# Half of the first pair's running maximum spread by TensorE, its weight conversions rearranged, and identity products in the front

**Trace summary.** The page is one execution under the profiler, slowest core; times in us unless marked ns, Lnnn a source line. Parts: engine busy times, 40 slices in busy tenths (PEclk is TensorE's granted clock), DMA queues, the critical chain, the costliest instruction groups (busy, mean ns, idle before and its releaser), DMA issues.

```text
span 1194.9 us, 33196 instructions
## 1 busy us (share of the span) xinstructions
PE 1098.6 (92%) x12496; PEld 811.8 (68%) x12496; DVE 1011.3 (85%) x2018; ACT 815.8 (68%) x1816; POOL 316.0 (26%) x231
## 2 busy tenths in 40 slices
PE   2239999999999999999999999999999999999997
PEld 1126777777777777777777776767777676767764
DVE  5787988889898988989898898989889898988754
ACT  3658676767768767775867777586777768677442
POOL 2323231412323231232323123232313223221200
PEclk9999999999999999999999999999999999999999
DMA  6832040312104030310303131030303103020000
GB/s 230 302 94 85 19 143 20 113 46 91 50 18 140 18 123 35 105 36 18 140 18 123 35 106 44 17 132 18 123 35 106 53 22 119 0 90 19 1 19 18
DMA packets 42773, 87.41 MB, mean 73 GB/s; under 512 B 6256, under 2 KB 15088, under 8 KB 42096
## 3 DMA queue, kind: packets, MB, share of 16 engines
q1 hardware_dynamic: 42736, 86.91, 21.4%
HBM read 78.25 MB, written 8.65 MB: 73 GB/s over the span
## 4 chain that ended last, share of the span: by engine, by line
PE 50%; DVE 28%; issue 10%; ACT 8%; DMA 2%; POOL 1%; SPq 0%; DVEq 0%; ACTq 0%; POOLq 0%
PE hid L900 23%; PE y L900 16%; PE u_lora L900 4%; PE ring L900 4%; DVE hid L593 3%; DVE hid L595 3%; ACT gv_h L446 2%; ACT hid L424 2%; PE gates_av L900 2%; DVE x L667 2%; DVE uc L659 2%; DVE st L648 2%; DVE qT_l L856 2%; DVE gv_l L605 2%; DVE gv_l L602 2%
## 5 line engine op out<-in xcount | busy, mean ns | idle before, releaser
L900 PE MATMUL hid<-xT_h,w_h 128*128 128x256 f16 x1024 | 280.0, 273 | 2.6 <-ACT hid L424 0.9
L900 PE MATMUL hid<-xT_h,w_l 128*128 128x256 f16 x1024 | 279.6, 273 | 0.0
L900 PE MATMUL hid<-xT_l,w_h 128*128 128x256 f16 x1024 | 279.6, 273 | 0.0
L424 ACT ACTIVATE hid<-hid,b1s 128x256 f32<-128x256 f32 x512 | 205.9, 475 | 65.2 <-DVE gv_l L605 39.6
L900 PE MATMUL y<-w_l,gv_h 128*128 128x512 f16 x512 | 194.0, 379 | 0.0
L900 PE MATMUL y<-w_h,gv_h 128*128 128x512 f16 x512 | 194.0, 379 | 0.0
L900 PE MATMUL u_lora<-a,gv_h 128*128 128x128 f16 x1024 | 150.5, 220 | 11.5 <-DVE xoo L759 6.7
L466 ACT ACTIVATE decay<-decay,acol 128x128 f32<-128x128 f32 x512 | 154.3, 386 | 6.4 <-DMA decay<-mscr 6.2
L444 ACT ACTIVATE gv_h<-hid 128x512 f16<-128x512 f32 x128 | 80.1, 625 | 109.5 <-DVE hid L593 109.4
L900 PE MATMUL y<-w_h,gv_l 128*128 128x512 f16 x512 | 149.2, 380 | 0.0
L404 POOL TENSOR_TENSOR st<-st,mhalf 128x16 f32<-128x16 f32 x32 | 102.4, 3199 | 158.8 <-DVE st L650 158.8
(11 more groups left out here) (187 smaller groups left out, 2426.1 us busy)
## 6 DMA issues: line engine op xcount, KB each, us to landing
decay<-mscr SPq DMA_DIRECT2D x64, 512.0 KB, 5.5
xin<-in_x SPq DMA_DIRECT2D x16, 512.0 KB, 3.4
kin<-in_ctx_T SPq DMA_DIRECT2D x16, 512.0 KB, 8.7
vin<-in_ctx_tok SPq DMA_DIRECT2D x16, 512.0 KB, 3.4
xres<-in_x SPq DMA_DIRECT2D x16, 512.0 KB, 8.0
out<-xoo SPq DMA_DIRECT2D x16, 512.0 KB, 2.8
hid<-in_w1t SPq DMA_DIRECT2D x2, 1024.0 KB, 10.0
xoo<-in_w2t SPq DMA_DIRECT2D x2, 1024.0 KB, 10.1
```

What stands on the lines that cost most here:

```text
L424: act.activation(hid[:, int(second), i % 2, k * T:(k + 1) * T], H[i % 2][:, k * T:(k + 1) * T], ACT.Gelu_apprx_tanh, bias=b1s[:, 2 * i + k ...
L900: return pe.matmul(out_, l, r, start=start, stop=stop, skip_group_check=True)
```

**Starting point.**

| what | before |
|---|---|
| median of 3 runs | 1197.13 us (1196.6 to 1199.78) |
| the profiled execution | 1196.63 us, its span 1194.9 us |
| TensorE, VectorE, ScalarE busy, share of the span | 92%, 85%, 68% |
| TensorE, VectorE, ScalarE busy, 0 to 80 us | 19.37, 54.43, 40.15 us |
| TensorE busy, 160 to 230 us | 68.49 us of 70 |
| TensorE busy, 90 to 100 us and 100 to 110 us | 8.12, 9.38 us |
| DMA share, 30 to 40 us and 40 to 50 us | 1.02, 1.03 |
| granted TensorE clock, all windows | 1.00 |

**Reference program.**

```python
x = x + tanh(g_xattn) * mlstm(layernorm(x), ctx, ctx)
x = x + tanh(g_ffn) * ffn(layernorm(x))
# mlstm, for each of 16 heads (32 wide)
D = exp(log_D - max_log_D)                   # log_D: causal, from the gates
C = (q @ k.T / sqrt(32)) * D
n = maximum(abs(C.sum(-1)), exp(-max_log_D))
h = (C / (n + EPS)) @ v                      # then a layernorm for each head
# ffn: two experts k of 8 for each token, F = 2048, LoRA rank 8
h = gelu(x @ W1.T + b1 + (x @ A1[k]) @ B1[k] * 2)
y = h @ W2.T + b2 + (h @ A2[k]) @ B2[k] * 2
res = sum over k of w[k] * y
```

**Modification.** M of pair 0 for its first sixteen rows is made in PSUM by sixteen TensorE products of a row of the identity with M (`m_rows`), and the exponentials read it there; DMAs spread the other two units of pair 0 only. For pair 0 the conversion of job 2 stands between the exponentials of units 0 and 1, and units 2 and 3 follow at step 3. The jobs are cut and ordered anew: W1 in quarters of its columns, the small weights as job 1. Eight jobs are converted ahead of body 0 and two (the last two quarters of W2) in its steps 0 and 1; TensorE waits for them at steps 6 and 7. The second x and the first residual are loaded earlier. TensorE does 10 and 28 products of the identity with itself, 512 columns each, ahead of the gates of pairs 0 and 1; their result is not used.

```diff
+        def up(q):
+            n = FF // 4
+            src = w1t[:, q * n:(q + 1) * n].rearrange("(c p) f -> p c f", p=P)
+            return [(src, 0, P, 0, FF)], [(0, FF, WS, [w[:, :, q * n:(q + 1) * n] for w in w1])]
+
+        def down(c):
             n = FC // 4
             src = w2t[c * n * P:(c + 1) * n * P, :].rearrange("(k p) d -> p k d", p=P)
-            jobs.append(([(src, 0, P, 0, n * D)],
-                         [(0, n * D, WS, [w[:, c * n:(c + 1) * n, :].rearrange("p k d -> p (k d)") for w in w2])]))
+            return ([(src, 0, P, 0, n * D)],
+                    [(0, n * D, WS, [w[:, c * n:(c + 1) * n, :].rearrange("p k d -> p (k d)") for w in w2])])
...
+        small = ([(a2t.rearrange("(k p) r -> p k r", p=P), 0, P, 0, o1),
+                  (a1r.rearrange("(c p) r -> p c r", p=P), 0, P, o1, o2),
+                  (b2lo, 0, R64, o2, o2 + D), (b2lo, R64, P, o2, o2 + D)],
+                 [(0, o1, WS, [a2[:, :, i, :] for i in range(2)]),
...
+        lora_b = ([(b1lo, 0, R64, 0, FF), (b1lo, R64, P, 0, FF)], [(0, FF, WS * LORA, [w[:, :] for w in b1w])])
+        jobs = [up(0), small, up(1), lora_b, down(0), up(2), down(1), up(3), down(2), down(3)]
+        place = [0, 1, 2, 0, 1, 2, 0, 1, 2, 1]
         parts = [len(job[1]) for job in jobs]
 
-        WSLOT = {(-2, 7): (0, 1, 2), (-1, 0): (3,), (-1, 1): (4,), (-1, 3): (5,), (-1, 4): (6,), (-1, 5): (7,),
-                 (-1, 6): (8,), (-1, 7): (9,)}
+        def ready(j):
+            return sum(parts[:j + 1])
+
+        WSLOT = {(-2, 7): (0, 1), (-1, 0): (2,), (-1, 3): (3,), (-1, 4): (4,), (-1, 5): (5,), (-1, 6): (6,), (-1, 7): (7,),
+                 (0, 0): (8,), (0, 1): (9,)}
...
+        def m_psum(j, h):
+            bank = (Y, H)[j % 2][h // 4]
+            return bank[:, (h % 4) * P:(h % 4 + 1) * P]
...
-                for j in range(4):
+                for j in range(4) if past(n - 1) else (2, 3):
...
                     load(0)
                     weights(0)
+                    weights(1)
+                    load_x(1)
                     sp.dma_start(lnsg[:, :], lnscale.partition_broadcast(P)).then_inc(ld_c.sem, 16)
                     sp.dma_start(b2g[:, :], b2.partition_broadcast(P)).then_inc(ld_c.sem, 16)
                     sp.dma_start(brb[:, 0, :], br.partition_broadcast(P)).then_inc(ld_c.sem, 16)
                     sp.dma_start(brb[:, 1, :], br.partition_broadcast(P)).then_inc(ld_c.sem, 16)
                     sp.dma_start(b1s[:, :], b1c).then_inc(ld_c.sem, 16)
-                    weights(1)
                     weights(2)
                     return
...
                     spread_m(0)
+                    sp.dma_start(xres[:, :, :], x_d[0]).then_inc(ld_r.sem, 16)
                     weights(3)
-                    load_x(1)
-                    sp.dma_start(xres[:, :, :], x_d[0]).then_inc(ld_r.sem, 16)
-                    weights(4)
                     load(1)
-                    for j in range(5, len(jobs)):
+                    for j in (4, 5, 6, 7, 8):
...
+                if isinstance(t, int) and t == 0:
+                    weights(9)
...
+                    by_pe = isinstance(m, int) and m == 0 and j < 2
+                    if by_pe:
+                        act.wait_ge(mb_p.sem, j + 1)
+                    else:
+                        act.wait_ge(m_bc[j].sem, m_bc[j].at(m - 1 if j < 2 else m, 16))
                     if j == 0:
                         act.wait_ge(mx_d.sem, mx_d.at(m, 4))
                     for h in hs:
                         d = unit(j)[:, h, :]
-                        last = act.activation(d, d, ACT.Exp, bias=acol[:, 8 * j + h:8 * j + h + 1], scale=-1.0)
+                        src = m_psum(j, h) if by_pe else d
+                        last = act.activation(d, src, ACT.Exp, bias=acol[:, 8 * j + h:8 * j + h + 1], scale=-1.0)
...
-                            decays(m, ((0, range(8)), (1, range(8)), (2, range(4))))
+                            decays(m, ((0, range(8)),))
+                            if not past(m - 1):
+                                weights(2)
+                            decays(m, ((1, range(8)),))
+                        if ok(m) and past(m - 1):
+                            decays(m, ((2, range(4)),))
...
+                    if i == 3 and ok(m) and not past(m - 1):
+                        decays(m, ((2, range(8)),))
+                        c_high(m, 2)
+                        decays(m, ((3, range(8)),))
...
+                        if isinstance(t, int) and t == 0:
+                            dve.wait_ge(w_lo.sem, ready(9))
...
+                        if isinstance(p, int) and p == 1:
+                            dve.wait_ge(mb_p.sem, 2)
...
+            def warm(t, ahead):
+
+                if isinstance(t, int):
+                    for _ in range(ahead.get(t, 0)):
+                        mm(Y[0][:, :].rearrange("p (a b) -> p a b", b=P), identh[:, :],
+                           identh[:, :].unsqueeze(1).to_broadcast([P, 4, P]), True, True)
...
-                if isinstance(t, int) and t == 0:
-                    pe.wait_ge(w_hi.sem, sum(parts[:-1]))
-                    pe.wait_ge(w_lo.sem, sum(parts[:-1]))
                 for i in range(NS):
+                    if isinstance(t, int) and t == 0 and i in (0, 7):
+                        need = {0: 7, 7: 9}[i]
+                        pe.wait_ge(w_hi.sem, ready(need))
+                        pe.wait_ge(w_lo.sem, ready(need))
+                    if isinstance(t, int) and t == -1 and i == 0:
+                        m_rows(0)
+                        m_rows(1)
...
+                        if isinstance(t, int) and t == 0 and i == 6:
+                            pe.wait_ge(w_hi.sem, ready(8))
+                            pe.wait_ge(w_lo.sem, ready(8))
...
+                            warm(t, {-2: 10, -1: 28})
...
+            def m_rows(j):
+
+                pe.wait_ge(mx_d.sem, mx_d.at(0, 2))
+                for h in range(8):
+                    row = ident[0:HB, 8 * j + h:8 * j + h + 1].to_broadcast([HB, P])
+                    last = mm(m_psum(j, h), row, MT[:, :], True, True)
+                last.then_inc(mb_p.sem, 1)
```

More of the change, by code:

```diff
@@ L164, in flamingo_kernel @@
         m_wr, st_o = cnt("m_wr", 16), cnt("st_o", 16)
+        mb_p = cnt("mb_p", 0)
         m_bc = [cnt(f"m_bc{j}", 16) for j in range(4)]
@@ L212, in flamingo_kernel @@
         o1 = FC * R64
         o2 = o1 + DC * AC
[L214 to L219, removed]
@@ L220, in flamingo_kernel @@
-        jobs.append(([(b1lo, 0, R64, 0, FF), (b1lo, R64, P, 0, FF)], [(0, FF, WS * LORA, [w[:, :] for w in b1w])]))
+        small = ([(a2t.rearrange("(k p) r -> p k r", p=P), 0, P, 0, o1),
+                  (a1r.rearrange("(c p) r -> p c r", p=P), 0, P, o1, o2),
+                  (b2lo, 0, R64, o2, o2 + D), (b2lo, R64, P, o2, o2 + D)],
+                 [(0, o1, WS, [a2[:, :, i, :] for i in range(2)]),
+                  (o1, o2, WS, [w[:, :, :].rearrange("p k r -> p (k r)") for w in a1]),
+                  (o2, o2 + D, WS * LORA, [w[:, :] for w in b2w])])
@@ L226, in staged @@
+        WSLOT = {(-2, 7): (0, 1), (-1, 0): (2,), (-1, 3): (3,), (-1, 4): (4,), (-1, 5): (5,), (-1, 6): (6,), (-1, 7): (7,),
+                 (0, 0): (8,), (0, 1): (9,)}
         def staged(j, c0, c1_, dst):
-            v = stage[j % SB][:, c0:c1_]
+            v = stage[place[j]][:, c0:c1_]
             return v if len(dst[0].shape) == 2 else v.rearrange("p (k r) -> p k r", r=dst[0].shape[2])
@@ L266, in weights @@
             def weights(j):
-                if j >= SB:
-                    sp.wait_ge(w_hi.sem, sum(parts[:j - SB + 1]))
-                    sp.wait_ge(w_lo.sem, sum(parts[:j - SB + 1]))
+                if place[j] in place[:j]:
+                    prior = max(i for i in range(j) if place[i] == place[j])
+                    sp.wait_ge(w_hi.sem, ready(prior))
+                    sp.wait_ge(w_lo.sem, ready(prior))
                 for src, p0, p1, c0, c1_ in jobs[j][0]:
-                    dst = stage[j % SB][p0:p1, c0:c1_]
+                    dst = stage[place[j]][p0:p1, c0:c1_]
                     if len(src.shape) == 3:
                         dst = dst.rearrange("p (a b) -> p a b", b=src.shape[2])
-                    sp.dma_start(dst, src).then_inc(ld_w[j % SB].sem, 16)
+                    sp.dma_start(dst, src).then_inc(ld_w[place[j]].sem, 16)
             def spread_m(n):
@@ L460, in decays @@
                 for j, hs in js:
-                    act.wait_ge(m_bc[j].sem, m_bc[j].at(m, 16))
+                    by_pe = isinstance(m, int) and m == 0 and j < 2
[3 more added lines that the diff above has]
+                        act.wait_ge(m_bc[j].sem, m_bc[j].at(m - 1 if j < 2 else m, 16))
                     if j == 0:
@@ L480, in weights @@
             def weights(j):
-                act.wait_ge(ld_w[j % SB].sem, 16 * sum(len(jobs[i][0]) for i in range(j % SB, j + 1, SB)))
```

(14 more changed lines are left out.)

**After the run.** The edit saved 0.62% of the run time.

| what | before | after |
|---|---|---|
| median of 4 runs | 1197.2 us (1196.6 to 1199.78) | 1190.44 us (1188.56 to 1190.97) |
| ratio to before, 95% interval | | 0.9938 (0.9924 to 0.9951) |
| span of the profiled execution | 1194.9 us | 1189.2 us |
| router of pair 0 starts on VectorE | 89.67 us | 80.21 us |
| first weighting of body 0 on VectorE | 100.60 us | 94.69 us |

What follows compares the result with a forecast made beforehand. TensorE was taken as the limit from body 0 on, so only the start of pair 0's feed-forward, less body 0's cost, counted. Terms: -9.6 + 4.5 - 1.0 = -6.1 us, giving 1191 us, range 1186 to 1195.5 us.

Steps and rivals of the forecast that it cites:

- The front: Ahead of body 0: first `Ct` 12.8 us earlier, less 3.2 us at step 3, so body 0 starts 9.6 us earlier.
- a longer step 3: Behind the first `Ct`: exponentials of units 2 and 3, 4.8 us, stand between the splits, costing an estimated 3.2 us.
- What body 0 gives back: Two conversions between body 0's first gelus: about 3 us, then 1 to 2 us more, +4.5 us, not won back by TensorE.
- this term: Identity products fill idle time; body 0's first 48 products at 0.115 us instead of 0.135 us would give 1 us.
- the way to the other side: Front gains only 5 us, body 0's conversions cost 8.4 us in sequence: about 1200.5 us; chance of slower 0.07.

**Why the prediction was right.**

The forecast was 1191 us from 1197; 1190.44 us was measured. The main cause of the gain is M of pair 0 by TensorE. With M spread by DMA, all other parts of the change in place and TensorE's program at the same length, the kernel took 1196.84 us, ratio 0.9993 (0.9984 to 1.0002) to the kernel before; with TensorE it takes 1190.44 us. ScalarE's exponentials start at 25.87 instead of 31.97 us, and these 6.1 us go through to `Ct` (34.12 against 40.26 us) and to the router of pair 0 (80.21 against 86.33 us). Of the 6.1 us only 2.8 are against the kernel before, whose exponentials started at 28.70 us; the other 3.3 are what the DMA route lost in the new order of the loads, where the 16 KB write of M takes 6.1 us instead of 2.2. That this comes from the loads in flight (DMA share 0.85 instead of 0.07 in 20 to 25 us) was not tried alone; it isn't the early x mainly, since with x late the write still takes 5.1 us (21.50 to 26.64 us). So the parts don't add up. With M by TensorE and the second x late (issued 2.4 us later than before) the kernel took 1202.82 us, since VectorE, which takes the statistics of x ahead of `Ct`, stood 15.35 us; with the early x and M by DMA nothing was gained. Each gain is real only when the other wait is gone.

**The front sets the gain, and its size.** The forecast said that the feed-forward of pair 0 would start 9.6 us earlier. The router came at 80.21 instead of 89.67 us: 9.46 us. That it is so close is luck, as errors inside it cancelled. It put the first `Ct` at 32.5 us, 12.8 us earlier, behind the exponentials and the mask; it came at 34.12 us, 11.1 us earlier. TensorE gave the first eight rows at 25.83 us, not near 24.4 us (its products ran 3.78 us from 22.05 us); and VectorE came to `Ct` without a wait, behind its own part of job 2 and three small operations, one of which took 1.31 us instead of 0.48 (the mask had ended at 33.35 us). The forecast took 3.2 us off for a longer step 3; 11.1 - 8.55 = 2.6 us were lost there. And 0.9 us, of which it said nothing, were won back behind step 3 (8.55 to 9.46 us).

**What body 0 gives back: the sum held, the mechanism didn't.** The forecast gave it 4.5 us: about 3 us as ScalarE's and VectorE's parts of the first conversion follow one another ahead of the first weighting, and 1 to 2 us for the second. Two trace points show 3.74 us: 9.46 us ahead at the router, 5.72 us where TensorE starts the first scores of the next pair in body 0 (98.50 against 104.22 us). The path is ScalarE's and TensorE's. The 48 products of the first two groups have 20 at the 0.21 us spacing instead of 12, 0.8 us by ScalarE's copy `zs` (87.63 against 96.28 us). ScalarE then converts (1.92 us) ahead of a gelu, and TensorE stands 2.19 us at the third group: the lead falls from 8.65 to 7.39 us, 1.26 us. After that wait TensorE's clock falls to 1.2 GHz, and sixteen products take 0.21 instead of 0.11 us: 1.67 us, to 5.72. VectorE's conversion, which the forecast blamed, wasn't what TensorE waited for there: the trace names the gelu as its releaser. Behind the second conversion the lead is about 1 us less for a while (125.09 against 129.83 us at a weighting, 4.74 us ahead); the last store is 5.7 us ahead (1186.0 against 1191.7 us). Where that 1 us goes and comes back from was not traced. Of the 3.74 us the 0.8 us at the first products don't belong to the conversions.

**Moving the two conversions back doesn't help.** With all ten ahead of body 0 the kernel took 1193.12 us: the front got 7.9 us longer, 3.36 of it a wait for the tenth job's load, and body 0 gave 4.0 us back. The forecast's 4.5 us for the two conversions was half a microsecond too high.

**The identity products bring no time; this term should have been nothing.** The forecast gave them 1.0 us of gain, on the ground that body 0's first 48 products would all run at the 2.4 GHz spacing. That 1.0 us of gain that didn't come and the 4.5 us of loss that came out at about 4 are why the whole sum, -6.1 us, still meets the time. With the products at 32 columns instead of 512 the kernel took 1189.66 us against 1190.44: their width brings nothing, and no cost of it is clear of the noise. They end at about 62 us, 16 us ahead of the feed-forward, and TensorE is back at a granted clock of 0.50 in 70 to 75 us and 75 to 80 us. Of body 0's first 48 products 20 are at half speed with them at full width and 12 with them narrow. But it is not the width that makes the number: with the identity products at full width and M spread by DMA, 12 were slow, with them at full width and the second x late 20, and with all ten conversions ahead of body 0 19. The Trainium skill, "TensorE: Matmul & The Clock Gate", Part 1, says that the same kernel shows different numbers of slow products from run to run; here each count is from one trace of a kernel, so no run shows how far the number varies within one.

**The range and the way to the other side.** The time lies in the forecast's range, 1186 to 1195.5 us. The feared case, a front that gains 5 us only, did not come. What could have turned the change over was not in the forecast at all: the same change less 38 products whose result nobody reads took 1225.43 us, and 1189.66 us when they were kept as instructions.

What stays open: the cast between the exponentials and the new order of the jobs were not tried alone, nor was M by TensorE tried in the kernel before with nothing else changed. The cast and the order, together with the early x and the two conversions in body 0, come to nothing measurable without M by TensorE.

**What to carry to other kernels.**

In a front where several engines wait for different loads, follow the chain up to the first instruction that needs all of them (here `Ct`) and price each wait against it: taking away one gains only what the next leaves, and a new order of the loads can make a small transfer late that others wait for (here a 16 KB write, 6.1 us instead of 2.2). A spread of 16 rows to all partitions through memory (two DMAs of 512 KB here) can be replaced by sixteen products on an idle TensorE. Work moved into a dense body is not free even when no engine there is full: look at which small operation (here a gelu) it stands ahead of, and what a 2 us wait does to TensorE's clock (here sixteen products at half speed). And leave an instruction out of a program with a long loop only with the row of instruction loads beside the time: keep the program's length with small stand-ins if you want to know what the work itself costs.

**What the runs showed of the hardware that was not expected.**

**The length of TensorE's program ahead of a loop can cost 8%.** The kernels of this study executed 12496 (before), 12566 (after, the two with narrow stand-ins, the one with the late x and the one with ten conversions ahead), 12528 (without identity products) and 12534 products (without the products of M; the profile counts the sixteen as 32) on TensorE; the differences all lie ahead of the loop. The first two lengths make 24 and 25 instruction loads, none of them in 300 to 1000 us, and run steadily. The others make 79 and 133, 45 and 82 of them in 300 to 1000 us, and take 1225.43 and 1293.7 us, with TensorE standing up to 4.1 us at a time for no releaser. In the slowest one such waits come to 59.7 us from 120 us on, and its products were busy 27 us longer (1146.5 against 1119.5 us, at a mean granted clock of 0.942 against 0.970) than in the same kernel with stand-ins. Both were cured by putting narrow products in the place of those left out (1189.66 and 1196.84 us; 1293.7 is 8.1% above the latter). A load is 16 KB (0.41 MB / 25). The Trainium skill, "Runtime: NRT & Kernel Launch", section "Instruction fetch mechanics", says that program code comes in blocks of 16 KiB, that crossing a block is mostly hidden, and that a taken branch to a block not held forces a load before execution goes on. The size agrees with the trace, and the stalls agree with its sentence on branches, though no view here shows the branch. Most loads brought no such wait here either: the slowest kernel has 128 loads from 120 us on and 22 such waits, 2.7 us each on the mean (59.7 / 22). Which boundary the loop crosses was not measured.

**A wait of 2.19 us in body 0 was followed by half speed each time, one of 0.93 us never.** In all six kernels with a conversion ahead of the second set of gelus TensorE stood 2.19 us there, behind waits of 0.69 and 0.88 or 0.89 us, and in all six sixteen products at the 0.21 us spacing followed, the first of them 0.2 to 1.2 us after the engine started again. In the two without it (before, and all ten conversions ahead) the third wait was 0.93 us, and no product behind it was slow.

**The clock column can say 1.00 where TensorE runs at half speed.** In the kernel before every window reads 1.00, the 48 products from 89.37 us among them, yet their starts lie 0.21 us apart up to 91.92 us and 0.11 us behind it. With the identity products narrow it reads 1.00 in 80 to 84 us too, over twelve slow starts, yet 0.58 in 92 to 96 us. In the kernel after the column follows the spacing (0.50 in 75 to 80 us). TensorE's starts are the safer reading. The Trainium skill, "TensorE: Matmul & The Clock Gate", section "Seeing it yourself", warns that the trace's clock events are unreliable; this case agrees.
